# Where normalised tokens join the residual: causal stage for one batch, feed-forward stage for three

**Profiler page.** How to read it: one execution, slowest core, us unless ns; L and a number is a source line. 1 busy time by engine, 2 the same in 40 slices (tenths; PEclk the granted TensorE clock), 3 DMA queues, 4 the chain that set the end, 5 groups by cost and what they waited for, 6 DMA issues and landing times. The chain is left out here.

```text
span 1503.2 us, 26898 instructions
## 1 busy us (share of the span) xinstructions
PE 1374.3 (91%) x9725; PEld 811.4 (54%) x9725; DVE 1124.6 (75%) x1803; ACT 854.8 (57%) x1573; POOL 379.7 (25%) x384
## 2 busy tenths in 40 slices
PE   6999895946999999999999999989999999879995
PEld 3655574722333333333333333335888888778884
DVE  3786572639999999999999999934666766546664
ACT  2445441400888888888888888885343344223331
POOL 0343267453513000000000000101222332335553
PEclk9999997965999999999999999999999999999998
DMA  5799755554254434423334434213666553355551
GB/s 183 269 321 341 265 181 203 109 99 95 65 93 107 65 58 65 65 52 55 52 45 65 65 64 65 74 51 49 162 138 173 171 159 100 103 188 174 172 181 53
DMA packets 116321, 187.68 MB, mean 125 GB/s; under 512 B 26645, under 2 KB 65961, under 8 KB 116197
## 3 DMA queue, kind: packets, MB, share of 16 engines
q1 hardware_dynamic: 90117, 124.55, 33.6%
q0 software_dynamic: 15616, 47.81, 11.1%
q10 hardware_dynamic: 10464, 13.64, 3.0%
HBM read 104.99 MB, written 81.88 MB: 124 GB/s over the span
## 5 line engine op out<-in xcount | busy, mean ns | idle before, releaser
L1793 DVE TENSOR_REDUCE i_saT<-h_banks 128x2 f32<-128x1024 f32 x512 | 617.8, 1221 | 34.5 <-PE h_banks L1669 26.8
L1762 ACT ACTIVATE h_p<-h_banks 128x512 f32<-128x512 f32 x1024 | 551.2, 598 | 152.8 <-PE h_banks L1688 137.5
L1709 PE MATMUL h_po<-h_p,h_v 128*32 128x256 f32 (+1 forms) x3728 | 319.1, 414 | 3.5 <-ACT h_p L1762 1.4
L1688 PE MATMUL h_banks<-h_q,h_k 50*128 50x512 f32 x1024 | 254.9, 496 | 11.6 <-ACT h_p L1762 6.0
L1669 PE MATMUL h_banks<-h_k,h_q 48*128 48x512 f32 x1024 | 222.8, 431 | 32.8 <-PEq L70 18.2
L1688 PEld LDWEIGHTS h_banks<-h_q,h_k 50*128 50x128 f32 x1024 | 95.9, 184 | 236.0 <-ACT h_p L1762 191.2
L1709 PEld LDWEIGHTS h_po<-h_p,h_v 128*32 128x32 f32 x3728 | 73.4, 108 | 170.9 <-issue 84.1
L2055 PE MATMUL f_ob<-w_experts,f_h 128*128 x1032 | 134.7, 286 | 11.9 <-issue 9.8
L2055 PEld LDWEIGHTS f_ob<-w_experts,f_h 128*128 128x128 f32 x1032 | 126.0, 191 | 21.1 <-issue 21.1
L1669 PEld LDWEIGHTS h_banks<-h_k,h_q 48*128 48x128 f32 x1024 | 101.1, 194 | 58.2 <-DVE i_saT L1793 33.6
L1565 POOL COPY h_v<-h_values 128x512 f32<-128x512 f32 x14 | 8.6, 614 | 463.1 <-DMA h_values<-vh_d 463.1
(11 more groups left out here) (262 smaller groups left out, 1673.2 us busy)
## 6 DMA issues: line engine op xcount, KB each, us to landing
h_q<-q_d SPq DMA_DIRECT2D x84, 128.0 KB, 5.9
h_k<-k_d SPq DMA_DIRECT2D x84, 128.0 KB, 6.9
ot_d<-h_o ACTq DMA_DIRECT2D x32, 256.0 KB, 2.4
q_d<-t_parts SPq DMA_DIRECT2D x12, 512.0 KB, 5.0
k_d<-t_parts SPq DMA_DIRECT2D x12, 512.0 KB, 5.2
rows_d<-h_place SPq DMA_DIRECT2D x4, 1056.0 KB, 4.4
rows_d<-f_rows SPq DMA_DIRECT2D x4, 1056.0 KB, 6.2
p_xin<-in_L_attn_x SPq DMA_DIRECT2D x8, 512.0 KB, 5.1
```

What stands on the lines that cost most here:

```text
L1688: ins = nc.tensor.matmul(bank_of(key, g), k6[r][at, p, j * P:(j + 1) * P], q6[r][at, p, c * CH:(c + 1) * CH], start=True, stop=True)
L1709: ins = nc.tensor.matmul(po[h * VW:(h + 1) * VW, at], vh[n % RING][:, j, h, :], probs[u % PR][:, h, at], start=j == 0 and (part == 0 or la ...
L1762: nc.scalar.activation(probs[u % PR][:, h, :], bank_of(("PAIR", f // SIDES), f % SIDES), ACT.Exp, scale=DH ** -0.5).then_inc(exp_done, 1)
L1793: nc.vector.tensor_reduce(halfmax[n % 2][:, m, :], both_banks(("SLOT", slot)), AX.X, ALU.max)\
```

**Timings so far.**

| what | us |
|---|---|
| median of 3 runs (lowest, highest) | 1502.27 (1500.78, 1505.69) |
| the profiled execution, its span | 1504.91, 1503.2 |
| PE busy, DVE busy | 1374.3 (91%), 1124.6 (75%) |
| ACT busy, POOL busy | 854.8 (57%), 379.7 (25%) |

**Task.**

```python
x = L0_attn_x                      # (4, 1024, 256)
xn = _layernorm(x, axis=-1)
x = x + _L0_attn_ref(xn, W) + _L0_ffn_ref(xn, ...)

def _L0_attn_ref(x, W):            # x is xn here
    kv = x @ W.T
    K, V = (kv[..., :d], kv[..., d:])
    scores = einsum('bqd,bkd->bqk', x, K) + mask      # causal, one head of 256
    return x + einsum('bqk,bkd->bqd', softmax(scores), V)

def _L0_ffn_ref(src, ...):         # src is xn here
    # 16 heads of 16, rotated q and k, full attention over 1024 tokens
    x = _rmsnorm(src + sa, norm1_w)
    # shared SwiGLU, and 2 of 8 experts for each token on a common hidden layer
    return _rmsnorm(x + shared + routed, norm2_w)
```

**Patch.** GpSimd adds xn to x for batch 0 only. The outputs of batches 1 to 3 leave the causal stage without xn; `finish` waits for the batch's rows instead. In the feed-forward stage GpSimd adds the chunk's xn (already loaded for the residual) to the ya part of its rows, for chunks 2 to 7, once a chunk. The load of the next xn waits for that addition, and so does the store of the rows. In the prologue one product of 512 columns that nobody reads follows each score product from the 17th on (24 in all).

```diff
-                def add_xn(b):
+                def add_xn():
-                    pool.wait_ge(rows_in[b % 2], (b // 2 + 1) * CausalInputs.LOADS * 16)
+                    pool.wait_ge(rows_in[0], CausalInputs.LOADS * 16)
                     for n, first in enumerate(XN_FROM):
...
-                add_xn(0)
-                add_xn(1)
+                add_xn()
                 turning.finish(pool, turning_links)
...
                 pool.wait_ge(key_ones_set, HeadInputs.AHEAD * SIDES)
-                add_xn(2)
                 for n in range(HeadInputs.AHEAD):
                     pool.wait_ge(keys_in[1], CausalInputs.LOADS * 16 * (n + 1))
-                    if n:
-                        add_xn(B - 1)
+                    pool.wait_ge(rows_in[1], CausalInputs.LOADS * 16 * (n + 1))
                     heads.load(pool, n, heads_in)
...
-                    dve.wait_ge(xn_added, b * len(XN_FROM) + XN_FROM.index(i - i % XN_TILES) + 1)
+                    if b == 0:
+                        dve.wait_ge(xn_added, XN_FROM.index(i - i % XN_TILES) + 1)
+                    elif u % QT == 0:
+                        dve.wait_ge(rows_in[b % 2], (b // 2 + 1) * CausalInputs.LOADS * 16)
...
+                def keep_busy():
+                    nc.tensor.matmul(po[:, :], q6[0][0:DOTS, 0, 0:P], k6[0][0:DOTS, 0, 0:CH], start=True, stop=True)
+
                 for m in range(ITEMS):
                     item(0, m)
+                    if m >= ITEMS // 2:
+                        keep_busy()
                 for m in range(HELD):
                     item(1, m)
+                    keep_busy()
                 pe.wait_ge(const_set, 2)
                 turn_maxima(0)
                 for m in range(HELD, LEAD * PER):
                     item(1, m)
+                    keep_busy()
...
+                def whole_ya(c):
+                    pool.wait_ge(routing.xn_in, (c + 1) * 16)
+                    pool.wait_ge(ya_in[c % 2], (c // 2 + 1) * 16)
+                    theirs = rows[c % 2][:, :, REST:REST + D]
+                    nc.gpsimd.tensor_tensor(theirs, theirs, xn[:, :, :], ALU.add).then_inc(ya_whole, 1)
...
+                    if WHOLE <= c + 1 < NCH:
+                        whole_ya(c + 1)
...
                 def load_xn(c):
+                    if c > WHOLE:
+                        wait.ge(ya_whole, c - WHOLE)
...
-                    wait.ge(ya_in[c % 2], (c // 2 + 1) * 16)
+                    if c < WHOLE:
+                        wait.ge(ya_in[c % 2], (c // 2 + 1) * 16)
+                    else:
+                        wait.ge(ya_whole, c + 1 - WHOLE)
```

More of the change, by code:

```diff
@@ L680, in _ @@
             def _(pool):
-                def add_xn(b):
-                    pool.wait_ge(rows_in[b % 2], (b // 2 + 1) * CausalInputs.LOADS * 16)
+                def add_xn():
+                    pool.wait_ge(rows_in[0], CausalInputs.LOADS * 16)
                     for n, first in enumerate(XN_FROM):
-                        count, t0 = b * len(XN_FROM) + n, b * S + first * P
                         at = slice(first, first + XN_TILES)
[L687 to L692, removed]
+                        if n:
+                            pool.wait_ge(xn_added, n)
+                        pool.dma_start(xn[:, :, :], xn_d[first * P:(first + XN_TILES) * P, :]
+                                       .rearrange("(j p) d -> p j d", p=P)).then_inc(xn_in, 16)
+                        pool.wait_ge(xn_in, (n + 1) * 16)
+                        nc.gpsimd.tensor_tensor(x[0][:, at, :], x[0][:, at, :], xn[:, :, :], ALU.add)\
                             .then_inc(xn_added, 1)
-                add_xn(0)
-                add_xn(1)
+                add_xn()
                 turning.finish(pool, turning_links)
@@ L1853, in feed_forward @@
         wso = ffw.shared_out
+        xn = inputs.xn
+        WHOLE = S // CH
         ident, picks, listed, x1, x1T = routing.ident, routing.picks, routing.listed, routing.x1, routing.x1T
@@ L1877, in feed_forward @@
         ya_in = sems("f_ya_in")
+        ya_whole = sem("f_ya_whole")
         zeros_stored = sem("f_zeros_stored")
```

**Forecast.** The prediction took the causal stage to be bound by units waiting on GpSimd's shared stream. Wait 22, clock 4, tail 8 and 1 more summed to 35 us off 1502.3, so 1467 us, range 1458 to 1479.

**Effect.** The edit saved 1.7% of the run time.

| kernel | median us (lowest, highest) | ratio to the kernel before, 95% interval |
|---|---|---|
| before | 1501.62 (1500.78, 1505.69) | |
| changed | 1476.51 (1474.44, 1477.94) | 0.9826 (0.9805 to 0.9848) |

The profiled execution took 1474.44 us, its span is 1472.7 us.

A forecast was written before the change was run, and what follows sets the result against it.

The forecast's parts named there:

- The stage's end is set by a chain of units that are short of nothing but this stream: Causal stage: its end is set by units lacking only the one GpSimd stream that the four batches share.
- 22 us for the wait: Causal stage: VectorE's 22.05 us wait for GpSimd's xn addition before batch 2's first output goes away, 22 us gained.
- 4 us from the clock: Causal stage: without the stall TensorE's granted clock no longer falls to 0.78 and 0.71, 4 us less for units behind.
- 8 us for the tail: Last causal product to head stage: loads and spreading lie under the causal units, 10 us in place of 18.
- 1 to 2 us for the added products: Prologue: added products fill TensorE's gaps; if they raise the clock, the warming products get shorter, 1 to 2 us gained.
- 0 to 1 us of cost in the feed-forward stage: Feed-forward stage: six GpSimd additions of about 2.5 us fit ahead of the residual, TensorE sets the pace.
- The strongest way to the other side: Feed-forward, six chunks: later xn load delays the residual over 6 us, additions slow VectorE; 1508 us, slower 0.02.
- The sum: Whole kernel: 22 + 4 + 8 + 1 = 35 us off 1502.3, so 1467 us.

**Why the prediction was right, and where its sum was not.**

**The main cause.** The causal stage ends at the later of two ends, that of the units and that of GpSimd's stream of work, and the change brings both forward. Before, GpSimd ended the stage: its last copy began at 321.26 us, and the first product of the head stage came at 327.66. With the additions for three batches taken out of its stream the last copy was at 268.94, the last causal products began 16.4 us earlier, and the head stage began at 296.95, 30.7 us earlier. That VectorE's wait alone was worth nothing is shown: when the loads and additions were kept in GpSimd's stream at the old places, but with no engine waiting for them and the rest of the change in place, the last causal products began 19.4 us earlier than before and the kernel still took 1508.75 us against 1507.47 (ratio 1.0009, 0.9992 to 1.0027). The other half, a shorter stream with the units as late as before, was not run. An estimate from the traces gives it 9 to 14 us of the 30.7. In the trace before, the last output ended at 314.99; with the changed kernel's pause of 3.4 us behind it the head stage could have begun at 318.4, 9.3 us before 327.66. If the last outputs had not had to wait for their stores either, it could have begun at 313.4, which is TensorE's end at 309.5 and the changed kernel's pause of 3.9 us. The rest needed the units to come earlier too.

**"The stage's end is set by a chain of units that are short of nothing but this stream": wrong for the kernel before, true of the changed one.** I took the 22.05 us that VectorE waited as saved time and put a shorter tail on top, as two separate terms. By the run just told, removing the wait alone is worth nothing measurable; the tail grows by what the units save, from 18.18 us of idle TensorE to 35.73. The terms may be added only because the change takes the work out of the stream as well, and the prediction gave no such condition for the 22 us.

**22 us for the wait: too large.** The output of unit 16, the first of batch 2, came 15.2 us earlier. With the wait gone and GpSimd's work left in its old places it came 20.3 us earlier, so the 22 us were nearly right for the wait by itself; what was overlooked are the transfers that the shorter stream moves. The step from unit 15 to 16 shrank by 20.9 us (from 24.00 to 3.10), but unit 15 itself came 5.7 us later (236.69, not 231.01), of which 2.0 us already stood at unit 7, the last of batch 0, and are scatter between executions. Before, the stores of the last rotation went out at 237 to 243 us, into a stretch in which the units stood still anyway; now they go out at 209 to 215, followed by the head loads, beside 2 MB of keys and 2 MB of rows for the last batch. VectorE waits 2.77, 5.10 and 1.50 us for its output stores. Holding back the first head loads took the waits there down to 2.7 us in sum, and 6.8 us of waits came 30 us later in their place. With four output tiles the store waits vanished, and the units waited 6.92 us for the rows instead. So what held the units there is, as far as these runs show, the transfers together: from 220 to 240 us the profile gives the DMA engines a busy share of 1.02 to 1.03, where it was 0.20 and 0.75 before. The Trainium skill, page "DMA: Bandwidth & Descriptors", section "Queues, rings and completion order", says that each DMA engine takes turns, packet by packet, between the queues that have work for it. The traces don't show the turns themselves, but what they show fits them: the 128 KB output stores landed in 5.5 us in the median of the crowded stretch (208 to 250 us, after), and in 2.0 us over 225 to 325 us before.

**4 us from the clock: not there.** The granted clock no longer falls to 0.78 and 0.71 around the wait; it is 0.99 over 230 to 300 us. But from unit 17 to the start of the last products it took 46.0 us before (260.04 to 306.01) and 45.9 us after (243.66 to 289.58). The low clock lay under the wait itself: 0.50 from 250 to 260 us before, and 1.00 again from 265 us on. Only the step from unit 16 to 17 gained, 1.2 us (5.03 to 3.87), and before it held another wait for GpSimd, of 2.03 us, in the timeline of VectorE:

```profile
260.04 0.48 DVE L852 SCALAR_TENSOR_TENSOR a_ya<-a_out,a_inv,c_x 128x256 f32<-128x256 f32 x1 [2.03 <-POOL c_x L692]
```

So no part of the stage's gain is seen to come from the clock.

**8 us for the tail: too small.** TensorE's pause before the head stage fell from 18.18 to 3.90 us, by 14.3. I had counted a pause of 10 us, with a store and the 6 us from GpSimd's end to the first product in it. But GpSimd's last copy came 52.3 us earlier, not some 25, and was no longer near the stage's end; from the last output the pause is 3.4 us (293.57 to 296.95).

**1 to 2 us for the added products: wrong.** The clock stayed at 0.50 beside them, as it did without them, and the warming products still took 3.54 us (3.31 without the added products). Alone, the products gave a ratio of 1.0015 (0.9996 to 1.0035); without them the change gave 0.9816, with them 0.9821, the kernel before taking 1507.47 us beside the one and 1507.77 us beside the other.

**0 to 1 us of cost in the feed-forward stage: held, as far as the traces tell.** Each addition took 2.43 to 2.45 us in a gap of GpSimd, no instruction of another engine was seen waiting for it, and TensorE was busy 34.00 of 34 us in the chunk before and after. The strongest way to the other side, a residual made late by the deferred xn load, did not happen: the five deferred loads went out 8.0 to 9.5 us before their use and landed within 3.9 to 6.2 us.

**The sum.** I said 35 us; the stage gave 30.7 us in the two traces and 28.2 us in a later pair of traces, and the medians say 25.1. That the sum came so near was partly luck: the units gave 16.4 us where I had counted 26 (22 for the wait and 4 for the clock), and the tail 14.3 us where I had counted 8, so two errors of 9.6 and 6.3 us went opposite ways. The time of 1476.51 us lies in the range of 1458 to 1479 near its upper edge, 9.5 us above the forecast. Of these, 5.4 us separate the two traces from the medians and about 4 are the prologue and the stage's shortfall. Where the 5.4 us come from stays open. The mean granted clock is on record for each execution of the changed kernel, and it was 0.968 to 0.969 in all four, while the times went from 1474.4 to 1477.9 us. For the kernel before, time and clock do go together: of 17 later executions, those at 0.960 to 0.961 took 1503.3 to 1506.4 us, and those at 0.950 to 0.953 took 1513.7 to 1517.9. But in the first measurement only the profiled execution has a clock beside it (0.958, with 1504.91 us).

**What to carry to other kernels.**

Where a stage ends with a barrier, add up each engine's stream to its end before counting a wait inside it: a wait of 22 us is worth nothing while the engine waited for still ends the stage, and taking the work off that engine brings both ends forward, its own and that of whoever waited. Ask also what ran under the wait: transfers that cost nothing while the units stood still can hold them up when they run. Work without use that shall raise TensorE's clock is kept only if the clock's row shows that it did.

**What the runs showed of the hardware that was not expected.**

The granted clock does not follow TensorE's busy share alone. In the stretch of 320 to 330 us of the changed kernel TensorE was busy 10.00 of 10 us, with products of 48 rows, and the clock stayed at 0.50. In the profiled execution with the head loads held back it stayed there far longer, behind the warming products and in the scored pairs of 50 rows; busy time by stretch, the columns as above:

```profile
350.00:360.00 10.00, 10.00 (x60) 3.10 (x58) 6.25 (x6) 5.38 (x10) 4.16 (x3) 0.50 0.29 97
360.00:370.00 10.00, 10.00 (x56) 3.45 (x60) 5.32 (x6) 4.94 (x10) 5.00 (x4) 0.50 0.17 56
370.00:380.00 10.00, 10.00 (x62) 3.31 (x54) 5.95 (x5) 4.89 (x11) 5.83 (x5) 0.54 0.19 52
380.00:390.00 10.00, 9.68 (x90) 3.38 (x86) 9.38 (x8) 9.03 (x17) 0.88 (x1) 1.00 0.08 28
```

The changed kernel in the same place:

```profile
350.00:360.00 10.00, 10.00 (x102) 3.73 (x98) 9.90 (x9) 8.59 (x17) 4.19 (x3) 1.00 0.27 100
360.00:370.00 10.00, 9.87 (x88) 3.48 (x88) 9.57 (x9) 8.92 (x18) 5.12 (x4) 1.00 0.19 54
```

Both head stages began within 0.2 us of each other, but the last products for the maxima began 13.3 us apart (961.9 and 948.6), and that profiled execution took 1493.58 us, at a mean clock of 0.958, where the kernel's other three took 1472.9 to 1480.8 us at 0.967 to 0.969. The run with the long GpSimd stream showed the same for shorter: 0.50 until 390 us, against 1.00 from 380 us on in the kernel before. The Trainium skill, page "TensorE: Matmul & The Clock Gate", section "Part 1: The HAM clock gate", says that the halved clock is the default, that activity releases it, and that the moment varies from run to run. The traces agree on the variation: the same work stood at 1.00 from 350 us in one execution and at 0.50 until 370 in another. That activity releases it can't be read from the busy share here, which was full for 30 us while the clock stood at 0.50 to 0.54.

A stage that GpSimd ended took 5.8 us from its last copy to the next stage's first product (321.87 to 327.66; 320.00 to 325.80 with the long stream), and one that the last output ended took 3.4 us from there (293.57 to 296.95), although that output's store went out only at 293.6 us and landed 1.7 us later. Why GpSimd's end costs more was not tried.
